# Float32r parts and paired row halves in a causal attention kernel

### Which function is being tuned?

```python
xn = layernorm(x)                                  # x: 2 x 1024 x 512, float32
q, k, v = split(clip(xn @ w_qkv.T, -8, 8))         # 32 heads of 16 columns each
q = layer_norm(q, q_ln_w, q_ln_b); k = layer_norm(k, k_ln_w, k_ln_b)
scores = q @ k.T * 16 ** -0.5 + slope[head] * (key_position - query_position)
scores = where(key_position <= query_position, scores, -inf)
s = (softmax(scores) @ v) @ w_out.T
g = silu(xn @ W.T + bias + sum_n lora_weights[n] * 2 * (xn @ lora_A[n].T) @ lora_B[n].T)
out = x + s * g
```

### Which lines change?

q and k are kept as two float32r parts instead of three bfloat16 parts, with three products of parts instead of six, and the negated maximum as two rows. A head needs 60 or 62 rows, so a quad's tiles hold two heads in rows 0 to 63 and two in rows 64 to 127; matmuls of the two halves are issued one behind the other, into different banks. The causal mask is added by two matmuls over 64 rows for each half. Maxima go in 19 slots of two banks a quad, one reduction each, in a ring of two slots. Exponents go bank by bank in a ring of three banks, with one ScalarE instruction for each bank. There are four buffers of exponents, and the product with V follows two units later. The loop step covers the second half of the queries of one quad and the first half of those of the next. Output is turned and normalised once a quad. The bias rows are converted to float32r by a GpSimd DMA at the start.

```diff
-TERMS = [(0, 0), (0, 1), (0, 2), (1, 0), (1, 1), (2, 0)]
...
+HALF = 64
+TERMS = [(0, 0), (0, 1), (1, 0)]
...
-K_EXP = R_MAX + PARTS
+K_EXP = R_MAX + 2
...
+UNITS = [(1, kb) for kb in (0, 7, 1, 6, 2, 5, 3, 4)] + [(0, kb) for kb in (0, 3, 1, 2)]
+NU, NU1 = 12, 8
+NPROB = 4
+LAG = 2
...
-        scratch = {(t, part): nc.dram_tensor(f"{t}{part + 1}_scratch", [B, D, S], BF16, kind="Internal").ap()
-                   for t in "qk" for part in range(PARTS)}
+        scratch = {(t, part): nc.dram_tensor(f"{t}{part + 1}_scratch", [B, D, S], F32R, kind="Internal").ap()
+                   for t in "qk" for part in range(2)}
...
-        turn = bank[3]
-        turn_b = turn[:, :].bitcast(BF16)
+        ering = bank[0:ERING]
+        out_t = bank[3]
+        slot_t = [score_t[:, 2 * i:2 * i + 2, :] for i in range(2)]
...
     def gpsimd(self, pool, n, par, k, pair):
-        pool.wait_ge(self.qk_p1, n + 1)
-        pool.tensor_tensor(self.rest[par][:, :, :], self.full[par][:, :, :], self.part[0][par][:, :, :],
-                           ALU.subtract).then_inc(self.qk_rest, 1)
-        pool.wait_ge(self.qk_p2, n + 1)
-        pool.tensor_tensor(self.part[2][par][:, :, :], self.rest[par][:, :, :], self.part[1][par][:, :, :],
-                           ALU.subtract).then_inc(self.qk_p3, 1)
-    def vector(self, v, n, par, k, pair):
-        v.wait_ge(self.qk_rest, n + 1)
-        v.tensor_copy(self.part[1][par][:, :, :], self.rest[par][:, :, :]).then_inc(self.qk_p2, 1)
+        pool.wait_ge(self.qk_hi, n + 1)
+        pool.tensor_tensor(self.part[1][par][:, :, :], self.full[par][:, :, :], self.part[0][par][:, :, :].bitcast(F32),
+                           ALU.subtract).then_inc(self.qk_lo, 1)
...
     def load(self, sp, n, s, q, k):
         for tile, t in ((k, 1), (q, 0)):
-            sp.dma_start(tile[0:N_ALIBI, :, :], self.alibi[t].rearrange("(m h) r s -> m r h s", h=QH)[bass.ds(n % (H // QH), 1)]
-                         .rearrange("a r h s -> (a r) h s")).then_inc(self.loaded[s], 16)
-            for j, term in enumerate(TERMS):
-                src = self.scratch["qk"[t], term[t]].rearrange("b (m h d) s -> (b m) d h s", h=QH, d=HD)
-                r0 = R_DOT + HD * j
-                sp.dma_start(tile[r0:r0 + HD, :, :], src[bass.ds(n, 1)].rearrange("a d h s -> (a d) h s"))\
-                  .then_inc(self.loaded[s], 16)
+            for g in range(2):
+                r0 = HALF * g
+                rows = self.alibi_r[t].bitcast(F32).rearrange("(m p g) r s -> g m r p s", p=2, g=2)[g]
+                sp.dma_start(tile[r0:r0 + N_ALIBI, :, :].bitcast(F32), rows[bass.ds(n % (H // QH), 1)]
+                             .rearrange("a r p s -> (a r) p s")).then_inc(self.loaded[s], 16)
+                for j, term in enumerate(TERMS):
+                    src = self.scratch["qk"[t], term[t]].bitcast(F32).rearrange("b (m p g d) s -> g (b m) d p s", p=2, g=2, d=HD)[g]
+                    r1 = r0 + R_DOT + HD * j
+                    sp.dma_start(tile[r1:r1 + HD, :, :].bitcast(F32), src[bass.ds(n, 1)].rearrange("a d p s -> (a d) p s"))\
+                      .then_inc(self.loaded[s], 16)
...
+                            w, nb, use = unit_cols(u)[1], unit_banks(u), exp_use(left, u)
+                            for x in range(nb):
+                                g, j = x % 2, x // 2
+                                src = ering[exp_bank(n, left, use + x)]
+                                act.wait_ge(exp_out[g], half_base(n, left) + half_use(left, u) + j + 1)
+                                if x == 0:
+                                    act.wait_ge(pv_done, unit_number(n, left, u) - NPROB + 1 + PV0)
+                                if nb == 4:
+                                    act.activation(prob[u % NPROB][:, 2 * g + j, 0:w], src[:, 0:w], ACT.Exp).then_inc(exp_done, 1)
+                                else:
+                                    act.activation(prob[u % NPROB][:, 2 * g:2 * g + 2, 0:w],
+                                                   src[:, 0:2 * w].rearrange("p (h w) -> p h w", w=w), ACT.Exp).then_inc(exp_done, 1)
+                        if u == U_TAKE0 and left < FIRST:
+                            take_output(n, left, -1, 0)
+                        if u == U_TAKE1 and 1 <= left < FIRST:
...
+                def maxima_slot(s, use, parity, pieces):
+                    if use is not None:
+                        pe.wait_ge(red_done, use - 1)
+                    dst = slot_t[parity]
+                    at = 0
+                    for p, qb, kc in pieces:
+                        w = piece_cols(qb, kc)
+                        diag = kc == qb // 4
+                        for g in range(2):
+                            rows = slice(HALF * g, HALF * g + K_MAX)
+                            mm = pe.matmul(dst[:, g, at:at + w], qT[s][rows, p, qb * P:(qb + 1) * P],
+                                           kT[s][rows, p, kc * CW:kc * CW + w], start=True, stop=not diag)
+                            if not diag:
+                                last = (p, qb, kc) == pieces[-1]
+                                if last:
+                                    mm.then_inc(red_out[g], 1)
+                        at += w
+                        if diag:
+                            for j in range(2):
+                                for g in range(2):
+                                    rows, cols = slice(HALF * g, HALF * (g + 1)), slice(P * g, P * (g + 1))
+                                    mm = pe.matmul(dst[:, g, at - P:at], mask_q[j][rows, cols], mask_k[j][rows, cols],
+                                                   start=False, stop=j == 1)
+                                    if j == 1 and (p, qb, kc) == pieces[-1]:
+                                        mm.then_inc(red_out[g], 1)
...
-                def apply_v(n, s, u):
+                    q0, w = unit_cols(u)
+                    nb, use = unit_banks(u), exp_use(left, u) + x
+                    g, j = x % 2, x // 2
+                    rows = slice(HALF * g, HALF * g + K_EXP)
+                    dst = ering[exp_bank(n, left, use)]
+                    if not (left == FIRST and exp_base(n, left) + use < ERING):
+                        pe.wait_ge(exp_done, exp_base(n, left) + use - ERING + 1)
+                    for k, p in enumerate([j] if nb == 4 else range(2)):
+                        mm = pe.matmul(dst[:, k * w:(k + 1) * w], kT[s][rows, p, kb * P:(kb + 1) * P],
+                                       qT[s][rows, p, q0:q0 + w], start=True, stop=not is_diag(u))
+                        if is_diag(u):
+                            half, cols = slice(HALF * g, HALF * (g + 1)), slice(P * g, P * (g + 1))
+                            for m in range(2):
+                                mm = pe.matmul(dst[:, k * w:k * w + P], mask_k[m][half, cols], mask_q[m][half, cols],
+                                               start=False, stop=m == 1)
+                    mm.then_inc(exp_out[g], 1)
+                def apply_v(n, s, left, u):
                     c, kb = UNITS[u]
-                    q0, w = unit_cols(c, kb)
-                    pe.wait_ge(exp_done, n * HU + 2 * u + 2 + EXP0)
+                    q0, w = unit_cols(u)
+                    first, final = (0, NU1 - 1) if c else (NU1, NU - 1)
+                    if u == first and not (left == FIRST):
+                        pe.wait_ge(o_taken, 2 * n + 1 + (u == NU1))
+                    pe.wait_ge(exp_done, exp_base(n, left) + exp_use(left, u) + unit_banks(u))
                     for h in range(QH):
                         mm = pe.matmul(out_t[32 * h:32 * h + 32, q0 - CW * c:q0 - CW * c + w], vq[s][:, kb, h, :],
-                                       prob[u % 3][:, h, 0:w], start=(kb == 0), stop=(kb == 4 * (c + 1) - 1))
+                                       prob[u % NPROB][:, 2 * (h % 2) + h // 2, 0:w], start=(u == first), stop=(u == final))
                     mm.then_inc(pv_done, 1)
-                def turn_out_weights(dc):
-                    if dc == 0:
-                        pe.wait_ge(wo_in, 16)
-                        pe.wait_ge(piece_max, QUADS * NP + PIECE0)
-                    if dc >= 2:
-                        pe.wait_ge(wo_lo_done, dc - 1)
-                    for t in range(4):
-                        mm = pe.transpose(score_q[dc % 2][:, t * P:(t + 1) * P], wo_raw[:, t, dc * P:(dc + 1) * P], ident[:, :])
...
-                quads(pe, step)
+                        if u == U_ROWS1 and left >= 1:
+                            use = rows1_use(left)
+                            turn_rows(1, n + 1, exp_base(n, left) + use if left < FIRST else None, ering[exp_bank(n, left, use)])
+                        if u == U_ROWS0 and left >= 2:
+                            use = rows0_use(left)
+                            turn_rows(0, n + 2, exp_base(n, left) + use, ering[exp_bank(n, left, use)])
+                        here = has_unit(left, u)
```

(171 more changed lines are left out.)

466 lines of the change are left out of this document (206 added, 260 removed).

### What does the profiler show before the change?

The page is one execution under the profiler, slowest core; times in us unless marked ns, Lnnn a source line. Parts: engine busy times, 40 slices in busy tenths (PEclk is TensorE's granted clock), DMA queues, the critical chain, the costliest instruction groups (busy, mean ns, idle before and its releaser), DMA issues. The chain is left out here.

```text
span 847.9 us, 17011 instructions
## 1 busy us (share of the span) xinstructions
PE 797.5 (94%) x5677; PEld 465.5 (55%) x5677; DVE 608.9 (72%) x1179; ACT 432.2 (51%) x650; POOL 100.1 (12%) x111
## 2 busy tenths in 40 slices
PE   4999999999958999999998999989999999999898
PEld 4788888888724444344444444444444444443686
DVE  4566666666695888778887787868887888871475
ACT  3223343334325666555664656646666666568432
POOL 1013343344350000000000000000000000000120
PEclk8999999999978999999999999999999999999999
DMA  8112322226485262350641515506325246000244
GB/s 273 38 36 78 100 81 80 87 75 104 100 138 121 33 85 46 43 77 11 86 62 26 86 27 60 85 3 86 53 34 87 39 49 85 3 1 1 79 168 150
DMA packets 58447, 60.96 MB, mean 72 GB/s; under 512 B 10585, under 2 KB 35561, under 8 KB 58381
## 3 DMA queue, kind: packets, MB, share of 16 engines
q1 hardware_dynamic: 58381, 60.01, 36.8%
HBM read 42.74 MB, written 16.78 MB: 70 GB/s over the span
## 5 line engine op out<-in xcount | busy, mean ns | idle before, releaser
L972 DVE TENSOR_REDUCE top<-bank 128x1 f32<-128x512 f32 (+3 forms) x584 | 365.9, 660 | 102.1 <-PE bank L835 81.1
L804 ACT ACTIVATE prob<-score_t 128x1024 f32<-128x1024 f32 (+3 forms) x384 | 293.4, 807 | 195.8 <-PE score_t L865 147.8
L832 PE MATMUL bank<-kT,qT 108*128 108x512 bf16 (+2 forms) x738 | 219.0, 334 | 18.8 <-issue 8.7
L862 PE MATMUL score_t<-qT,kT 111*128 111x512 bf16 (+3 forms) x768 | 200.6, 332 | 9.7 <-DMA qT<-mrow 8.6
L832 PEld LDWEIGHTS bank<-kT,qT 108*128 108x128 bf16 x738 | 72.7, 99 | 175.0 <-DVE top L972 125.8
L874 PE MATMUL bank<-prob,vq 128*32 128x512 f32 (+3 forms) x1536 | 165.5, 497 | 0.0
L862 PEld LDWEIGHTS score_t<-qT,kT 111*128 111x128 bf16 x768 | 74.6, 99 | 72.5 <-ACT prob L804 15.4
L865 PE MATMUL score_t<-ident_b,mask_b 128*128 128x128 bf16 x512 | 102.4, 223 | 0.0
L835 PE MATMUL bank<-mask_b,ident_b 128*128 128x128 bf16 x490 | 96.5, 225 | 0.0
L493 PE MATMUL score_t<-wt_hi,xT_hi 128*128 128x512 f32 x256 | 73.1, 407 | 1.2 <-DVE wt_lo L576 1.2
L493 PE MATMUL score_t<-wt_hi,xT_lo 128*128 128x512 f32 x256 | 68.9, 391 | 0.0
(11 more groups left out here) (104 smaller groups left out, 660.3 us busy)
## 6 DMA issues: line engine op xcount, KB each, us to landing
kT<-k_scratch SPq DMA_DIRECT2D x96, 128.0 KB
qT<-q_scratch SPq DMA_DIRECT2D x96, 128.0 KB
q_scratch<-part SPq DMA_DIRECT2D x48, 128.0 KB, 1.8
k_scratch<-part SPq DMA_DIRECT2D x48, 128.0 KB, 1.8
xt<-_attn_hidden_states_dram SPq DMA_DIRECT2D x16, 256.0 KB, 2.7
xc<-_attn_hidden_states_dram SPq DMA_DIRECT2D x16, 256.0 KB, 2.8
out_dram<-y SPq DMA_DIRECT2D x16, 256.0 KB, 2.0
qT<-mrow SPq DMA_DIRECT2D x128, 3.0 KB
```

What stands on the lines that cost most here:

```text
L804: act.activation(prob[u % 3][:, 2 * j:2 * j + 2, 0:w], score_t[:, 2 * j:2 * j + 2, 0:w], ACT.Exp).then_inc(exp_done, 1)
L832: mm = pe.matmul(dst[:, x * w:(x + 1) * w], qT[s][0:K_MAX, h, qb * P:(qb + 1) * P], kT[s][0:K_MAX, h, kc * CW:kc * CW + w], start=True, st ...
L862: mm = pe.matmul(score_t[:, h, 0:w], kT[s][0:K_EXP, h, kb * P:(kb + 1) * P], qT[s][0:K_EXP, h, q0:q0 + w], start=True, stop=not is_diag(c, ...
L972: v.tensor_reduce(top[:, kc, qb, h0:h0 + nh], ring[p % len(ring)][:, 0:nh * w].rearrange("p (h w) -> p h w", w=w), AX.X, ALU.max).then_inc ...
```

### How long did it take before?

| quantity | value |
|---|---|
| time, median of 3 runs | 846.79 us (846.56 to 848.14) |
| span of the profiled execution | 847.9 us |
| TensorE busy (matmul) | 797.5 us, 94% |
| TensorE busy (weight load) | 465.5 us, 55% |
| VectorE busy | 608.9 us, 72% |
| ScalarE busy | 432.2 us, 51% |
| GpSimd busy | 100.1 us, 12% |
| mean granted TensorE clock | 0.978 |

### Faster or slower?

Slower: a run takes 3.0% more time than it did.

The changed kernel takes 872.66 us (median of 4 runs, 868.44 to 878.52) against 846.81 us (4 runs of the kernel before): a ratio of 1.0305, 95% interval 1.0258 to 1.0351. It is slower. The forecast was 768 us, range 725 to 820.

A forecast was written before the change was run, and what follows sets the result against it. TensorE was taken to bound attention, 32.4 of 33 us a quad; halved score passes give about 24.5, engine coupling 28, saving 5 us sixteen times, about 80 us: 768 us predicted, range 725 to 820.

The forecast's parts named there:

- 28 us a quad: Attention: three engines within 10% of each other, tied by two slots and three banks, not all full; saves 5 us sixteen times.
- the sum: Whole kernel: 5 us saved in each of sixteen quads, about 80 us; first quad's start and last's end cost slightly more.
- both passes lose half, 7.9 us together: Two score passes, about 7.9 us each a quad: paired heads cost what one costs now, TensorE falls to about 24.5 us.
- the coupling of the engines: Attention: exponent pair halves get banks one ScalarE instruction apart, so some do not overlap; 24.5 us becomes 28 a quad.
- taken to stay as they were: Causal masks on TensorE: twice the matmuls, issued in pairs, so no change in time.
- as said: Product with V on TensorE: its time stays unchanged.
- all-or-nothing case: Score passes: each half needs its own float32r weight load, halves do not run together, about 890 us; slower overall 0.11.
- a little more than now: Start of the first quad and end of the last: each costs slightly more than before; no size given.
- The strongest way to the other side: Halves do not run together: passes keep 15.8 us, doubled masks add about 3.4, kernel about 890 us; slower overall 0.11.
- 23 and 23 forecast: Busy time a quad: VectorE 23 us through fewer reductions, smaller splits, one normalisation; ScalarE 23 us through single-bank exponents.
- The end did not cost more, as was forecast: End of the last quad: forecast to cost a little more than before; no size given.

### Why was the prediction wrong?

The forecast was 768 us, from 28 us a quad. The kernel takes 872.66 us, 3.05% more than before. Two steps of the forecast failed above all. The largest part of the error is the 28 us itself: a quad takes 31.25, which is 52 us over sixteen quads. What turned the small gain that was left into a loss is a term that the sum put at nothing without a reason: what the loop over the quads costs where it branches back, 38.0 us instead of 11.3.

1. **Main cause of the slowdown: the loop's branch back now falls into the load of a quad.** The prediction did not look at the turn of the loop, where it branches back after three quads, at all. At each of three turns the compute engines stand still until the load of a quad's q and k, 1.9 MB for 14 us, has nearly left the DMA engines: 9.2, 9.4 and 5.8 us of idle time on TensorE, then 5 to 13 us at 1.2 GHz. Three turns add 38.0 us to quads of 31.25 us; in the kernel before, whose load went out 8 us behind the turn, they added 11.3. With the loop written out and nothing else changed the kernel took 834.28 us, 38 us less and 1.4% below the kernel before. With the loop kept and an eighth of the bytes in each load (128 of 1024 columns, the rest left out), the idle times fell to 2.2, 2.4 and 2.5 us and the three turns added 14.4 us. So the branch costs some us by itself, and the bytes in flight beside it cost the rest. That it is the fetch of instructions that queues behind the load fits this (between 378 and 390 us the trace has three packets of the instruction queue, the last in the 2 us in which TensorE resumes), but no run isolated the queue.

2. **"I take 28 us a quad": mis-sized; it is 31.25.** The direction was right: 32.84 us fell to 31.25. The step that failed is "both passes lose half, 7.9 us together", which took TensorE's work to 24.5 us before 3.5 us were added for the coupling of the engines. By the starts of the matmuls in one quad, the score matmuls went from 16.5 to 13.4 us, 3.1 less, and the masks, taken to stay as they were, from 5.6 to 7.0. The product with V stayed at 9.4, as said. Two score matmuls of the two halves do start 3 to 14 ns apart, so the pairing works, but a pair of 512 columns rarely took the 0.22 us that one costs before: in six usual quads 18 of 108 pairs took at most 0.25 us, 84 took 0.31 to 0.35, and 6 took longer. Three reasons were tried:
   - Waits for ScalarE's three banks. With exponent instructions of 64 columns, which leave out most exponents, a quad took 29.0 us, so these waits cost at least 2.2 us; some were left in that run. That is the coupling that the forecast expected, and what was measured of it is less than the 3.5 us. The Trainium skill, TensorEngine Tiling, section PSUM Bottleneck, says that tiling does not speed up the emptying of PSUM, which may become the bottleneck after a fourfold speedup of TensorE; the trace agrees as far as these 2.2 us.
   - The type float32r: the thought was that its longer weight loads are hidden by no matmul. With short exponents and bfloat16 operands (the lower halves left out) a quad took 27.3 us on average, 1.7 less (2.7 in the best quads), and 101 of 132 pairs took at most 0.25 us, against 18 of 132 with short exponents alone. A weight load takes 184 ns in float32r and 95 in bfloat16. The run changed the type of both operands, so that the weight load is the reason is argued; that the type is, is shown. The prediction had this only as an all-or-nothing case (two loads, no pairing, 890 us), and put no part of it into the sum. The Trainium skill, TensorE: Matmul & The Clock Gate, section LDWEIGHTS (loading the stationary operand), says that the time of a weight load goes by its columns and not by its rows; the traces agree: 62 rows take 184 ns where the projection's 128 rows take 188 to 189.
   - Units of 256 and 128 columns, in which all matmuls of one half are issued ahead of those of the other. Alternating the halves shortened one from 1.06 to 0.75 us, but the wait for both banks took the gain back: 31.16 us a quad. The three costs hide one another, so they do not add up.

   In the best quads with light exponents and bfloat16, 26.3 us, the score matmuls took 9.8 us, the masks 5.8 and the product with V 9.4: there the halving is nearly reached (8.6 would be 16.5 less 7.9). A pair ahead of a product with V took 0.32 to 0.33 us in either type. Why other quads of that run take up to 29.5 us stays open.

3. **That the start of the first quad costs "a little more than now": mis-sized, it is 19.7 us at the end of the first quad.** 6.3 of them arise before the projection: the conversion of the bias rows goes through the DMA engines while the weights load, and the second block of weights comes at 17.4 us instead of 10. Converted later (loop written out in both), the projection began at 31.1 us, and the ratio to the kernel before went from 0.986 to 0.976, by the times from 834.28 to 830.29 us; but only 1.5 us of the gain were left at the end of the first quad, so most of it was waited away. The other 13.4 lie in the entry to attention. There the changed kernel has maxima of a second quad to take before it goes on, and stays at a granted clock of 0.50 from 245 to 285 us, where the kernel before is back at 1.00 from 265 us. It also waits 5.7 us for that quad's load, but the kernel before waits 7.7 us there for the rows of its maxima. The figure is not firm: with the loop written out the same quad ended at 308.05 us instead of 312.23. This is read from the traces; no run isolated it.

4. **The strongest way to the other side was half right.** It was "the two halves do not run together", each needing its own weight load of float32r, at 890 us. They run together, and the time came out slower for a reason that no row of the sum touched, the turns. But float32r does keep most pairs at 0.31 to 0.35 us, between the 0.22 of full pairing and the 0.44 of none. Its sum was also off: 3.4 us more in each of sixteen quads give about 901 us, not 890.

5. **What held.** In a stretch of 33 us VectorE went from 26.95 to 24.9 us busy and ScalarE from 20.5 to 22.5; scaled to a quad of 31.25 us that is 23.6 and 21.3, against 23 and 23 forecast. The end did not cost more, as was forecast: from the last of the thirteen marks of GpSimd on it was 1.8 us less.

In sum, of an error of 105 us: 28 against 31.25 us a quad is 52, the turns are 27, the start 20; some us are left over, since the stretches come from one profiled execution of each kernel. The change alone, without turns and start, would have been a gain of 1.6 us a quad.

### What carries over to other kernels?

A loop's branch back is a place in the schedule with a cost of its own, and it grows with what the DMA engines carry at that moment; when a change moves a large load, look where the branch falls, and write the loop out (measured here) or put the load behind it (as in the kernel before; not tried alone). Price two matmuls in the two row halves by a pair in its real neighbourhood, with its weight loads and the bank that it waits for, not by half the columns: here half the columns held in bfloat16 and mostly did not in float32r. And when one wait is removed, look for the next one on the same engine before counting the gain.

### What did the runs show of the hardware?

- With the same instructions, TensorE's idle time at the first branch back was 9.2 us with the DMA engines at a share of 0.85 and 2.2 us with them at about 0.1; at the other two it was 9.4 and 5.8 against 2.4 and 2.5 us.
- With all twelve quads of the loop written out, nine more than its body holds, nothing was paid for the length: 31.2 to 31.3 us in every quad, with the same loads beside it.
- After idle times of 9.2, 9.4 and 5.8 us the granted clock was 0.50 for about 5, 12 and 13 us after the restart; after 2.9 us in the kernel before it was 0.50 too, for about 3 us.
- Two matmuls of 512 columns in the two row halves took 0.22 to 0.24 us together in bfloat16 where no product with V followed; in float32r with the same short exponents 0.34 for the first pair of a run and 0.23 for the next.
- Four mask matmuls of 64 rows, two for each half, took about 0.1 us where pairs followed each other, as much as two masks of 128 rows before; over a whole quad the masks rose from 5.6 to 7.0 us.
